# Turning the fp16 query and key stacks by transposing DMAs instead of on TensorE

**Profile.** How to read it: one execution, slowest core, us unless ns; L and a number is a source line. 1 busy time by engine, 2 the same in 40 slices (tenths; PEclk the granted TensorE clock), 3 DMA queues, 4 the chain that set the end, 5 groups by cost and what they waited for, 6 DMA issues and landing times. The chain is left out here.

```text
span 4676.0 us, 90461 instructions
## 1 busy us (share of the span) xinstructions
PE 4280.4 (92%) x28864; PEld 2612.1 (56%) x28864; DVE 3515.2 (75%) x8105; ACT 3304.1 (71%) x7177; POOL 2206.3 (47%) x3211
## 2 busy tenths in 40 slices
PE   6999999999999994899999999995799999999997
PEld 2323223232323222677777777774577777777776
DVE  4898888989898963676767767663577777777775
ACT  1787777877777882777777777773577777777774
POOL 5545545454545412544545444440554555555452
PEclk7999999999999996999999999997999999999999
DMA  1000000000000002000000000002000000000000
GB/s 32 19 2 22 15 17 15 17 13 20 20 10 13 17 11 65 13 14 20 14 19 15 16 18 17 19 11 67 11 20 23 20 26 21 27 23 19 27 19 26
DMA packets 112624, 95.03 MB, mean 20 GB/s; under 512 B 20312, under 2 KB 109996, under 8 KB 112172
## 3 DMA queue, kind: packets, MB, share of 16 engines
q1 hardware_dynamic: 102668, 86.08, 6.2%
q10 hardware_dynamic: 9504, 3.16, 0.3%
HBM read 55.13 MB, written 25.17 MB: 17 GB/s over the span
## 5 line engine op out<-in xcount | busy, mean ns | idle before, releaser
L397 ACT ACTIVATE a_probs<-a_psum 128x512 f32<-128x512 f32 x2048 | 1130.7, 605 | 351.5 <-PE a_psum L350 348.4
L426 DVE TENSOR_REDUCE a_row_max<-a_psum 128x1 f32<-128x512 f32 x2048 | 1304.6, 682 | 94.6 <-PE a_psum L334 80.4
L334 PE MATMUL a_psum<-a_stacks 48*128 48x512 f16 x2048 | 683.1, 388 | 8.5 <-DVE a_row_max L426 7.1
L350 PE MATMUL a_psum<-a_stacks 50*128 50x512 f16 x2048 | 650.8, 382 | 17.7 <-ACT a_probs L397 14.9
L1203 POOL TENSOR_SCALAR l_clipped<-l_squares_sum 128x16 f32<-128x16 f32 x128 | 34.9, 273 | 1076.0 <-DVE l_squares_sum L1080 1076.0
L357 PE MATMUL a_psum<-a_probs,a_v_ones 128*17 128x512 f32 x4096 | 539.0, 598 | 0.0
L1104 DVE CUSTOM_DVE_ANT_0 l_probs<-l_psum,l_mask 128x256 f32<-128x256 f32 (+1 forms) x1024 | 355.3, 403 | 222.4 <-PE l_psum L930 222.4
L350 PEld LDWEIGHTS a_psum<-a_stacks 50*128 50x128 f16 x2048 | 151.6, 93 | 644.4 <-issue 543.7
L1034 ACT ACTIVATE l_probs<-l_probs,l_neg_max 128x256 f32<-128x256 f32 (+1 forms) x1024 | 500.5, 495 | 1.4 <-DVE l_neg_max L1104 0.3
L1214 POOL TENSOR_TENSOR l_work_a<-l_work_a,l_work_b 128x512 f32<-128x512 f32 x256 | 380.0, 1484 | 217.8 <-DVE l_work_a L1094 217.0
L1027 ACT COPY l_probs_t<-l_psum 128x512 f32<-128x512 f32 (+1 forms) x512 | 285.9, 558 | 237.9 <-PE l_psum L939 237.7
(11 more groups left out here) (148 smaller groups left out, 10063.3 us busy)
## 6 DMA issues: line engine op xcount, KB each, us to landing
l_x<-x_scratch SPq DMA_DIRECT2D x128, 128.0 KB, 4.5
a_x_in<-x SPq DMA_DIRECT2D x8, 1024.0 KB, 5.4
a_x_res<-x SPq DMA_DIRECT2D x8, 1024.0 KB, 5.4
x_scratch<-a_x_out SPq DMA_DIRECT2D x64, 128.0 KB, 1.8
x_scratch<-l_x_out SPq DMA_DIRECT2D x64, 128.0 KB, 4.5
l_x_in<-x_scratch SPq DMA_DIRECT2D x64, 128.0 KB, 4.1
out<-l_x_out SPq DMA_DIRECT2D x64, 128.0 KB, 1.7
l_normed<-l_y SPq DMA_DIRECT2D x128, 63.5 KB
```

Of the source, the lines that this page charges most:

```text
L334: pe.matmul(max_banks[s.n % 3], stacks[rows, s.slot, 0, pair, s.t * P:(s.t + 1) * P], stacks[rows, s.slot, 1, pair, s.part * HALF:(s.part ...
L350: pe.matmul(score_banks[s.n % 3], k_rows, q, start=True, stop=True).then_inc(scores_ready, 1)
L397: act.activation(probs[:, s.n % (2 * GRP)], score_banks[s.n % 3], ACT.Exp, scale=float(INV_SCALE)).then_inc(probs_ready, 1)
L426: dve.tensor_reduce(row_max[:, s.part, s.j, s.t:s.t + 1], max_banks[s.n % 3], AX.X, ALU.max, negate=True)\
```

**Timings so far.**

| | before |
|---|---|
| median of three runs | 4674.16 us |
| profiled execution, its own time | 4677.77 us |
| its span | 4676.0 us |
| TensorE matmuls busy over the span | 4280.4 us (92%) |
| VectorE busy | 3515.2 us (75%) |
| ScalarE busy | 3304.1 us (71%) |
| GpSimd busy | 2206.3 us (47%) |
| 300 to 1,700 us (attention): VectorE, ScalarE, GpSimd busy | 1260.8, 1081.3, 684.9 us |
| mean granted TensorE clock, 300 to 1,700 us | 1.00 |

**Reference program.**

```python
def _L0_attn_ref(x, Wq, bq, Wk, bk, Wv, bv, Wo):
    B, S, D = x.shape          # 8, 1024, 256
    H = 16; hd = D // H        # 16
    q = (x @ Wq.T + bq).reshape(B, S, H, hd).transpose(0, 2, 1, 3)
    k = (x @ Wk.T + bk).reshape(B, S, H, hd).transpose(0, 2, 1, 3)
    v = (x @ Wv.T + bv).reshape(B, S, H, hd).transpose(0, 2, 1, 3)
    q = _apply_rope(q, cos, sin); k = _apply_rope(k, cos, sin)
    scores = softmax(einsum('bhqd,bhkd->bhqk', q, k) * inv_scale, axis=-1)
    out = einsum('bhqk,bhkd->bhqd', scores, v).transpose(0, 2, 1, 3).reshape(B, S, D)
    return out @ Wo.T
x = _layernorm(x + _L0_attn_ref(x, ...))
x = _layernorm(x + _L0_ffn_ref(x, ...))     # two windowed-attention layers
```

**Change tried.** The four TensorE transposes and the ScalarE copy of a stack step are left out. SyncE waits for GpSimd's terms and for the earlier readers of the slot, and then issues four DMAs with `transpose=True`, each of 128 by 128 fp16 elements, from `source` in SBUF to `stacks` in SBUF. TensorE's products wait on the new semaphores `stacked`, and GpSimd waits on them before it refills a buffer of `source`. The stack steps no longer take a turn of the spare bank.

```diff
-        put(place + AT["stack"], "stack", True, t=t, slot=u % G)
+        put(place + AT["stack"], "stack", t=t, u=u, slot=u % G)
...
+        stacked = [sem(f"a_stacked_{k}") for k in range(2)]
...
                 if s.kind in ("row_max", "scores"):
-                    s.stack_need = stack_ready.get(s.slot, 0)
+                    s.stack_need = stack_ready.get(s.slot)
...
+                if s.kind == "scores":
+                    last_read[s.slot] = s.n + 1
                 if s.kind == "stack":
-                    stack_ready[s.slot] = s.m + 1
+                    s.readers = last_read.get(s.slot, 0)
+                    stack_ready[s.slot] = [16 * GRP * ((s.n + 2 - k) // 2) for k in range(2)]
...
+                        if s.kind == "stack":
+                            sp.wait_ge(dropped_done, 2 * (s.n + 1))
+                            sp.wait_ge(lo_done, 2 * (s.n + 1))
+                            if s.readers:
+                                sp.wait_ge(scores_ready, s.readers)
+                            for w in range(2):
+                                for j in range(GRP // 2):
+                                    pair = source[:, s.n % 2, w, 2 * j:2 * j + 2, :].rearrange("p j r -> p (j r)")
+                                    sp.dma_start(stacks[:, s.slot, w, j, s.t * P:(s.t + 1) * P], pair, transpose=True)\
+                                      .then_inc(stacked[s.n % 2], 16)
...
-                        if s.kind == "stack":
-                            pe.wait_ge(dropped_done, 2 * (s.n + 1))
-                            pe.wait_ge(lo_done, 2 * (s.n + 1))
-                            for w in range(GRP):
-                                pair = source[:, s.n % 2, w // 2, w % 2 * 2:w % 2 * 2 + 2, :].rearrange("p j r -> p (j r)")
-                                ins = pe.transpose(misc_half[:, w * P:(w + 1) * P], pair, ident_h[:])
-                            ins.then_inc(misc_filled, 1)
                         if s.kind == "row_max":
                             if s.stack_need:
-                                pe.wait_ge(misc_taken, s.stack_need)
+                                for k in range(2):
+                                    pe.wait_ge(stacked[k], s.stack_need[k])
...
-                        if s.kind == "stack":
-                            act.wait_ge(misc_filled, s.m + 1)
-                            act.copy(stacks[:, s.slot, :, :, s.t * P:(s.t + 1) * P].rearrange("p w j q -> p (w j) q"),
-                                     misc_half[:, 0:GRP * P].rearrange("p (w q) -> p w q", w=GRP)).then_inc(misc_taken, 1)
...
                             if s.n >= 2:
-                                pool.wait_ge(misc_filled, stack_m[s.n - 2] + 1)
+                                pool.wait_ge(stacked[s.n % 2], 16 * GRP * (s.n // 2))
```

More of the change, by code:

```diff
@@ L251, in passes @@
             steps = plan_attention()
-            stack_m = [s.m for s in steps if s.kind == "stack"]
+            last_read = {}
             max_m = [s.m for s in steps if s.kind == "max_rows"]
@@ L297, in _ @@
                         sp.wait_ge(max_row_stored, rows)
+                    for k in range(2):
+                        sp.wait_ge(stacked[k], max(done[k] for done in stack_ready.values()))
                 @block.tensor
@@ L301, in _ @@
                     for s in steps:
-                        if s.kind in ("x_transpose", "qk_project", "v_project", "stack", "max_rows",
+                        if s.kind in ("x_transpose", "qk_project", "v_project", "max_rows",
                                       "divide", "out_transpose", "out_project") and s.m:
```

**After the run.** The edit cost 4.1% of the run time.

| | before | after |
|---|---|---|
| median of four runs | 4672.26 us | 4866.71 us |
| profiled span | 4676.0 us | 4862.8 us |
| ratio to before, 95% interval | | 1.041 (1.0385 to 1.0435) |
| from the page: TensorE, ScalarE busy | 4280.4, 3304.1 us | 4273.5, 3179.6 us |
| VectorE, GpSimd busy | 3515.2, 2206.3 us | 3505.6, 2204.7 us |

The account below looks back on a forecast made before the run. It took VectorE's row-maximum reductions to bound the attention, at 51.5 us per group of four heads, with TensorE and ScalarE close. Net 4674 - 50 gained + 112 of stack waits = 4736, say 4740 us, range 4615 to 5350.

Parts of the forecast that it names:

- The direction and the place of the loss: Attention, start of each four-head group: TensorE waits for the last block's stack, so slower, 4740 us; chance of slower 0.62.
- The price of a transposing DMA: SyncE's queue: 1.28 us per issue, double a plain one's 0.64, plus a landing of 1.8 us; 6.9 us for four.
- The gain: Attention: transposes (102 us) off TensorE and a copy (153 us) off ScalarE; VectorE absorbs about half of TensorE's share; 50 us gained.
- the wait per group: Start of each group: TensorE waits 1 to 6 us for the last stack, 3.5 in the middle, 32 times, 112 us.
- the room: Last block's stack: 5.9 us from GpSimd's terms finished at 806.40 to the old copy's end at 812.26.
- the time that a stack needs: Last block of a group: four issues of 1.28 us plus landing, 6.9 us, often 2.56 us more behind other issues.
- The queue just holds: SyncE's queue: 41 us of transposes per group, with row maxima, stores and loads about 48 of 51.5 us.

**Why the prediction was wrong: the late stacks cost twice what was summed.**

The main cause of the 194 us is lateness at the start of each group. With the stack steps, and so GpSimd's split and the same 1,024 transposing DMAs, planned 16 of a group's 64 places (about 13 us) earlier, the kernel took 4672.25 us, as before the change (4677.17 us on that chip); as changed it took 4866.71 us.

- **The direction and the place of the loss held.** The prediction said 4740 us, 66 us more than before, because TensorE would wait at the start of each group of four heads for the last block's stack. The kernel lost 194 us, and TensorE does wait there: 24 times from 300 to 1,700 us, 130.8 us in all, where it had waited for no stack before.
- **The price of a transposing DMA held.** Nothing measured ahead had one; I took twice a plain issue, 1.28 us, and a landing of 1.8 us, so 6.9 us for the four of a block. Measured: 1.232 us an issue, and the last of four landed about 1.1 us behind the end of its issue, so some 6.1 us. By the Trainium skill, VectorE: DVE Perf Modes, section The three transpose paths, a 128 by 128 transpose of bf16 elements takes 1309 ns by DMA and 390 ns on TensorE. The trace, with fp16 elements, has 1.232 us of queue time, near the former, and 2.3 us from the start of an issue to its landing. On TensorE it has 222 ns for one and 0.40 us for four together, less than the page's figure, and here the trace decides.
- **The gain was about right.** I summed 50 us for work taken off TensorE and ScalarE. With only a quarter of the new DMAs, and so three quarters of the stacks' contents left stale, the kernel took 4632.67 us, 44.5 us below before.
- **The step that failed is the wait per group.** I put it at 1 to 6 us, 3.5 in the middle, 112 us in all. The loss to be explained is 194 + 44 = 238 us, or 7.4 us for each of 32 groups. The wait itself came to 130.8 / 24 = 5.5 us. Both sides of its sum were off, and they partly cancelled, so it is in part luck that it came within 2 us of 3.5.

The first side is the room. I took 5.9 us from GpSimd's end at 806.40 us to the end of a copy at 812.26 us, but these are of two different blocks: the block copied at 812.26 had left GpSimd at 800.21, as the count of blocks in the trace shows. In the kernel before, GpSimd finished a group's last block 12.1 us ahead of the first product that reads it at starts behind a group that also computes projections, and 6.2 us ahead at the others. These rows of its timeline show one of each (GpSimd's last piece, then the product):

```profile
833.89 0.70 POOL L524 TENSOR_SCALAR a_source<-a_rest 128x64 f16<-128x64 f32 x2
...
846.66 0.39 PE L334 MATMUL a_psum<-a_stacks 48*128 48x512 f16 x1
```

```profile
888.88 0.70 POOL L524 TENSOR_SCALAR a_source<-a_rest 128x64 f16<-128x64 f32 x2
...
895.80 0.39 PE L334 MATMUL a_psum<-a_stacks 48*128 48x512 f16 x1
```

The second side is the time that a stack needs. I had 6.9 us and often 2.56 us more. Over the 24 starts it took 12.0 us on average from GpSimd's end to TensorE's product, and 5.7 of them went by before the block's first DMA was issued at all. SyncE works in order: at one start it stopped at 917.18 us for 3.4 us at the wait for the row maxima, with a block ready since 915.79 us behind it, and then sent the maxima and two blocks, eight transposes in 10.88 us, where I had counted four. GpSimd itself finished 2 to 3 us closer to the moment at which TensorE wanted the stack, as it now waited for the DMAs to free its buffers: 274.5 us from 300 to 1,700 us, where it had waited 57.5 us for TensorE's transposes.

The other 2 us per group are left by subtraction. I put them down to the granted clock, which I had left out; that is an estimate. After TensorE had been busy for 0.46 of 4.3 us, it was at 0.50, the 1.2 GHz level, for 5.2 us, and the same product took 0.58 us where it took 0.38 before; 5.2 us at half the clock can cost up to 2.6 us. Over 300 to 1,700 us the mean of that product rose from 380 to 397 ns and the mean clock fell from 1.00 to 0.93. No run took the clock's share away by itself.

- **"The queue just holds" was nearly true, and it is a limit on the gain.** I had 48 of 51.5 us per group. As changed, the queue stood still for 226 of 1,400 us, so its throughput did not set the pace of 57.8 us per group. With the steps planned earlier it is nearly full, 50.45 us of issues in a row for a group of 50.9 us. GpSimd waits for the DMAs before it refills a buffer, the score product waits 23.9 us for row maxima where it waits 0.3 us with three quarters of the transposes left out, and the kernel only equals the one before. That the full queue is what hides the 44 us is read from these waits; no run took it away in the early-planned kernel without another cost.

The Trainium skill, DMA: Bandwidth & Descriptors, section Rules for kernel authors, advises to issue a DMA early and to wait on it late, so that the fixed cost overlaps. The run with the earlier steps agrees: 194 us for 13 us of lead.

Open: how the lateness splits between standing behind the row maxima and plain latency. Giving those small DMAs to ScalarE brought the changed kernel from 4867 to 4784 us, but with the earlier steps the same move cost 58 us, so that the estimate of about 140 us for the first and 54 us for the second rests on a subtraction.

**What to carry to other kernels.**

When a transform moves from an in-order compute engine to a DMA queue, plan its start anew: add the issues of everything that stands ahead of it in that queue's list, the waits that the list itself makes, and the landing, and compare that with the lead its place gives. Then compare the queue's issue time per iteration with the iteration: 32 transposes at 1.23 us beside a few plain DMAs fill 50 us, and even with enough lead this way only equalled four TensorE transposes of 0.40 us and a ScalarE copy of 0.60 us per block. When reading the room that a step has, make sure that both ends are of the same block: with two buffers, the producer is a block ahead. A short wait of TensorE can cost more than its length when the granted clock falls behind it.

**What the runs showed of the hardware that was not expected.**

- Transposing DMAs of 128 by 128 fp16 elements, SBUF to SBUF, hold SyncE's queue for 1.232 us each (1.093 at the least), twice the 0.61 us of a 2 KB plain one, and land 2.3 us after the start of the issue.
- Four plain issues from ScalarE took 2.60 us, as long as from SyncE, and in the middle of a chain of exponentials two such sets per group cost 58 us over the kernel, net of what they relieve on SyncE's queue, or 0.9 us per set of 2.60, although ScalarE had idle time.
- One wait of TensorE of about 4 us was followed by 5.2 us at the 1.2 GHz level.
